# Attention kernel: W_out summed onto y one batch later, the mask in the reciprocals, X in two fp32r parts

**Profile.** The page is one execution under the profiler, slowest core; times in us unless marked ns, Lnnn a source line. Parts: engine busy times, 40 slices in busy tenths (PEclk is TensorE's granted clock), DMA queues, the critical chain, the costliest instruction groups (busy, mean ns, idle before and its releaser), DMA issues.

```text
span 430.1 us, 18552 instructions
## 1 busy us (share of the span) xinstructions
PE 407.9 (95%) x7857; PEld 310.2 (72%) x7857; DVE 323.5 (75%) x588; ACT 276.1 (64%) x644; POOL 272.8 (63%) x263
## 2 busy tenths in 40 slices
PE   8899999999999999999899999999999899999993
PEld 3677768777687777768677787777768677786752
DVE  8976567887688688777777677788767767786784
ACT  8795756758476685756667576685757567575440
POOL 5735565774576767477575665866567575667573
PEclk9999999999999999999999999999999999999999
DMA  7734546447554454745547565364845545553302
GB/s 218 292 106 131 195 156 226 159 133 253 174 205 169 158 203 141 253 137 174 196 121 242 176 189 188 107 232 157 253 156 174 206 142 192 180 197 130 133 32 100
DMA packets 29626, 75.12 MB, mean 175 GB/s; under 512 B 4392, under 2 KB 8872, under 8 KB 29544
## 3 DMA queue, kind: packets, MB, share of 16 engines
q1 hardware_dynamic: 29544, 73.93, 51.0%
HBM read 51.70 MB, written 10.42 MB: 144 GB/s over the span
## 4 chain that ended last, share of the span: by engine, by line
PE 81%; DVE 7%; ACT 6%; issue 4%; POOLq 0%; ACTq 0%; DVEq 0%; POOL 0%
PE sc L1070 15%; PE pv L1102 8%; PE dn L1118 7%; PE misc L987 7%; PE misc L937 6%; PE misc L947 6%; PE misc L978 6%; PE misc L938 5%; PE misc L939 4%; PE mx L1060 3%; PE sc L1084 3%; PE mx L1056 3%; ACT PT L591 3%; DVE R L673 3%; PE misc L953 2%
## 5 line engine op out<-in xcount | busy, mean ns | idle before, releaser
L429 POOL TENSOR_TENSOR mex<-nmx,i2b 128x512 bf16<-128x512 bf16 x127 | 133.9, 1075 | 103.3 <-DVE nmx L806 103.3
L591 ACT ACTIVATE PT<-sc,nb 128x256 f32<-128x256 f32 x256 | 109.2, 476 | 83.4 <-PE sc L1084 82.9
L806 DVE TENSOR_REDUCE nmx<-mx 128x8 bf16<-128x512 f32 x128 | 81.9, 682 | 17.2 <-PE mx L1060 16.5
L1070 PE MATMUL sc<-Qz,ks 64*64 64x128 f32 x2048 | 70.9, 275 | 0.5 <-ACT Qz L534 0.3
L1070 PEld LDWEIGHTS sc<-Qz,ks 64*64 64x64 f32 x2048 | 55.2, 132 | 14.1 <-issue 13.0
L442 POOL TENSOR_TENSOR Odl<-On,Odh 128x512 fp32r<-128x512 f32 x30 | 40.9, 1364 | 26.5 <-DVE Odh L831 26.5
L1102 PEld LDWEIGHTS pv<-PT,Vz 128*32 128x32 f32 x2048 | 32.4, 109 | 28.4 <-ACT PT L591 18.5
L1102 PE MATMUL pv<-PT,Vz 128*32 128x64 f32 x2048 | 45.6, 223 | 3.9 <-ACT PT L591 3.6
L303 POOL TENSOR_TENSOR Gl<-G,Gh 128x512 fp32r<-128x512 f32 x32 | 40.0, 1271 | 4.4 <-DVE Gh L841 4.4
L1118 PE MATMUL dn<-PT,third 128*32 128x128 f32 x1024 | 40.9, 274 | 2.0 <-DVE Kz L784 0.9
L437 POOL TENSOR_TENSOR R<-R,Y 128x512 f32<-128x512 f32 x30 | 38.3, 1277 | 4.6 <-DVE R L673 4.6
(11 more groups left out here) (138 smaller groups left out, 815.0 us busy)
## 6 DMA issues: line engine op xcount, KB each, us to landing
XT<-xT_in SPq DMA_DIRECT2D x16, 512.0 KB, 5.9
GT<-gT_in SPq DMA_DIRECT2D x16, 512.0 KB, 6.7
X<-x_in SPq DMA_DIRECT2D x16, 512.0 KB, 3.4
rbs<-kept SPq DMA_DIRECT2D x31, 256.0 KB
G<-g_in SPq DMA_DIRECT2D x15, 512.0 KB, 4.1
maskb<-mask_in SPq DMA_DIRECT2D x15, 512.0 KB, 4.7
Qz<-qs SPq DMA_DIRECT2D x60, 128.0 KB, 3.2
y_out<-R SPq DMA_DIRECT2D x15, 512.0 KB, 5.6
```

The costliest lines, as they stand in the source:

```text
L429: nc.gpsimd.tensor_tensor(mex[:, n % 2, r], nmx[:, n % 2, r, :, None].to_broadcast([C, 2 * HR, CH]), i2b[:, None, :].to_broadcast([C, 2 * ...
L591: nc.scalar.activation(PT[:, n % 2, c].rearrange("p (r a) q -> p r (a q)", r=RG), SC[:, :, C * c:C * c + C], ACT.Exp, bias=nb[:, col:col + ...
L806: nc.vector.tensor_reduce(nmx[:, n % 2, r, :], MX[r][:].rearrange("p (h k) -> p h k", k=CH), AX_X, ALU.max, negate=True).then_inc(mx_taken, 1)
L1070: ins = pe.matmul(SC[o, r, C * c:C * c + C], ks[k, par, tokens(s, c)], slots(Qz[par][k, :, tokens(s, c)], e), start=(c == 0), stop=False, ...
```

**Timings so far.**

- time, median of 3 runs: 432.04 us (430.51 to 433.64)
- the profiled execution's time: 432.01 us
- its span: 430.1 us
- TensorE busy: 407.9 us (95%)
- VectorE busy: 323.5 us (75%)
- ScalarE busy: 276.1 us (64%)
- GpSimd busy: 272.8 us (63%)
- chain that ended last, by engine: TensorE 81%, VectorE 7%, ScalarE 6%, issue 4%

**Task.**

```python
res_p2r = xca(heads(rgb, wq_rgb), heads(geo, wk_point), heads(geo, wv_point)) @ proj_p2r.T
res_r2p = xca(heads(geo, wq_point), heads(rgb, wk_rgb), heads(rgb, wv_rgb)) @ proj_r2p.T
y = transpose(rgb + res_p2r) + transpose(geo + res_r2p)
...
scores = einsum('bnqhd,bnkhd->bnhqk', qh, kh) * scale + where(km > 0, 0.0, NEG)
out = einsum('bnhqk,bnkhd->bnqhd', softmax(scores), vh).reshape(N, T, C)
out = (out @ W_out.T + b_out).transpose(0, 2, 1) * masks + y
return (out - mean(out)) * rsqrt(var(out) + EPS)
```

**Patch.**

- y of a batch is no longer made in the batch's last quarter and copied to SBUF. It is made one batch later, in the same PSUM group as the W_out product of that batch (`out0`, `out1`), and VectorE adds the masked bias on the way out. GpSimd's sum of the two is gone.
- The mask is multiplied into the reciprocals of the row sums (a new 128x128 VectorE product, `mask_recips`, with a new small load per batch).
- X is rounded to fp32r by ScalarE (`high_x`), the rest subtracted by GpSimd (`split_x`); WYX is split likewise on VectorE. The product by X is then three fp32r passes in place of one float32 product. The last batch keeps the float32 product.
- Gh and Gl get a third buffer, WYG, WYX and their parts a second. The orders of work on ScalarE and VectorE and the places of the listed products change.

```diff
-PLACE = {0: ["bo", "V0", "M", "k0", "k1"], 1: ["A", "V1", "q0", "S"], 2: ["QA", "wo0", "q1", "wo1", "PM"], 3: ["y0", "y1"]}
+PLACE = {0: ["bo", "V0", "M", "k0", "k1"], 1: ["A", "V1", "q0", "S"], 2: ["q1", "QA", "out0"], 3: ["PM", "out1"]}
+PLACE_LAST = {0: ["M"], 1: ["A", "out0", "S"], 2: ["QA", "out1", "PM"], 3: ["y0", "y1"]}
...
# GpSimd
-            def tail(at, j):
...
-                nc.gpsimd.tensor_tensor(r, r, Y[:, nxt(at), HALF * j:HALF * j + HALF], ALU.add).then_inc(added, 1)
+            def split_x(at, j):
+
+                past(pool, x_high, at, 1, 0, 1)
+                cols = slice(HALF * j, HALF * j + HALF)
+                nc.gpsimd.tensor_tensor(Xl[:, cols], X[:, cols], as32(Xh[:, cols]), ALU.subtract).then_inc(x_split, 1)
...
+                if back:
+                    split_x(before(at), 0)
                 spread_max(at, 2)
                 if back:
+                    split_x(before(at), 1)
                     split_od(before(at), 1)
...
                 spread_max(at, 3)
-                if back:
-                    tail(at, 0)
-                    tail(at, 1)
...
# ScalarE
-                if name in ("y0", "y1"):
-                    j = int(name[1])
-                    past(act, added, at, 2, -2, j + 1)
-                    nc.scalar.copy(Y[:, at.par, HALF * j:HALF * j + HALF], src[:]).then_inc(out_sem(at, name), 1)
+            def high_x(at):
+
+                past(act, x_in, at, 16, 0, 16)
+                if at.b() > 0:
+                    wait_use(act, misc_ready, at, "out1", 1)
+                nc.scalar.copy(Xh[:], X[:]).then_inc(x_high, 1)
...
-                exps(at, 1, 1)
+                exps(at, 1, 1, 2, 3)
                 if more:
                     evict_v(at, 1)
-                exps(at, 1, 2, 3)
-                if more:
                     evict_q(at, 0)
                     narrow_q(at, 0)
...
-                exps(at, 3, 0, 1, 2)
-                if not is_last(at):
-                    layer0(at, "y0")
-                exps(at, 3, 3)
-                if not is_last(at):
-                    layer0(at, "y1")
+                exps(at, 3, 0, 1, 2, 3)
+                if more:
+                    high_x(at)
...
# VectorE
-                masked(at, R[:], j)
...
+                src = take(dve, at, f"out{j}")
+                cols = slice(HALF * j, HALF * j + HALF)
+                nc.vector.scalar_tensor_tensor(out=R[:, cols], in0=maskb[:, cols], scalar=bo[:], in1=src[:],
+                                               op0=ALU.mult, op1=ALU.add).then_inc(out_sem(at, f"out{j}"), 1)
...
+                    if not is_last(at):
+                        nc.vector.tensor_copy(WXh[:, at.par], WYX[:, at.par]).then_inc(wx_high, 1)
+                        past(dve, wx_high, at, 1, 0, 1)
+                        nc.vector.tensor_tensor(WXl[:, at.par], WYX[:, at.par], as32(WXh[:, at.par]), ALU.subtract).then_inc(wx_split, 1)
...
+            def mask_recips(at, j):
+
+                past(dve, rden_done, at, 2, 0, j + 1)
+                past(dve, mrc_in, at, 16, 0, 16)
+                nc.vector.tensor_tensor(rc[:, j], rc[:, j], mrc[:, j], ALU.mult).then_inc(rc_masked, 1)
...
                 maxima(at, 3)
                 if back:
                     tail(at, 0)
+                if is_last(at):
                     tail(at, 1)
-                layer0(at, "PM")
+                    layer0(at, "PM")
...
                 if more:
                     maxima(following(at), 0)
+                    layer0(at, "PM")
+                    if back:
+                        tail(at, 1)
                 if more and has_front(following(at)):
                     high_g(following(at))
...
# TensorE
-                    product(dst[:], WYh[:], WYl[:], Gh[:, at.par, cols], Gl[:, at.par, cols], stop=False)
-                    ins = pe.matmul(dst[:], WYX[:], X[:, cols], start=False, stop=not is_last(at))
...
+            def layer0_out(dst, at, cols):
...
+                if is_last(at):
+                    past(pe, x_in, at, 16, 0, 16)
+                    evicted(pe, at, "PM")
+                    pe.matmul(dst, WYX[:, at.par], X[:, cols], start=True, stop=False)
+                else:
+                    past(pe, wx_split, at, 1, 0, 1)
+                    past(pe, x_split, at, 2, 0, cols.stop // HALF)
+                    product(dst, WXh[:, at.par], WXl[:, at.par], Xh[:, cols], Xl[:, cols], stop=False)
+                past(pe, wy_split, at, 1, 0, 1)
+                n = turn_of(at)
+                product(dst, WYh[:, at.par], WYl[:, at.par], Gh[:, n, cols], Gl[:, n, cols], start=False, stop=False)
...
-                dst = put(pe, at, f"wo{j}")
+                dst = put(pe, at, f"out{j}")
+                layer0_out(dst[:], before(at), slice(HALF * j, HALF * j + HALF))
                 past(pe, od_split, at, 2, -1, j + 1)
-                product(dst[:], WOh[:], WOl[:], Odh[:, j], Odl[:, j]).then_inc(ready_sem(at, f"wo{j}"), 1)
+                product(dst[:], WOh[:], WOl[:], Odh[:, j], Odl[:, j], start=False).then_inc(ready_sem(at, f"out{j}"), 1)
```

More of the change, by code:

```diff
@@ L30 @@
 AX_X = mybir.AxisListType.X
-PLACE = {0: ["bo", "V0", "M", "k0", "k1"], 1: ["A", "V1", "q0", "S"], 2: ["QA", "wo0", "q1", "wo1", "PM"], 3: ["y0", "y1"]}
-ORDER = [name for s in range(NQ) for name in PLACE[s]]
+PLACE = {0: ["bo", "V0", "M", "k0", "k1"], 1: ["A", "V1", "q0", "S"], 2: ["q1", "QA", "out0"], 3: ["PM", "out1"]}
+PLACE_LAST = {0: ["M"], 1: ["A", "out0", "S"], 2: ["QA", "out1", "PM"], 3: ["y0", "y1"]}
 FRONT = ["q0", "q1", "k0", "k1", "V0", "V1"]
@@ L36 @@
 WARM = 6
-BACK = ["wo0", "wo1"]
+BACK = ["out0", "out1"]
 OUTS = {"V0": 2, "V1": 2}
@@ L42, with placed @@
 QT = HALF // 2
+def placed(b):
+    return PLACE_LAST if b == B - 1 else PLACE
 def names_of(b):
@@ L50, in names_of, with program @@
         return []
-    return [name for name in ORDER if name not in ELSEWHERE and not (b == 0 and name in BACK) and not (b == B - 1 and name in FRONT)
-            and not (b > 0 and name == "bo")]
-def program(nc, x, g, xT, gT, mask, mask_ck, w_first, w_second, w_third, wo, out):
+    order = [name for s in range(NQ) for name in placed(b)[s]]
+    return [name for name in order if name not in ELSEWHERE and not (b == 0 and name in BACK) and not (b > 0 and name == "bo")]
+def program(nc, x, g, xT, gT, mask, mask_ck, mask_rc, w_first, w_second, w_third, wo, out):
     with ExitStack() as ctx:
@@ L66, in program @@
         G = sb("G", [C, 2, T])
-        Gh, Gl = sb("Gh", [C, 2, T], F32R), sb("Gl", [C, 2, T], F32R)
+        Gh, Gl = sb("Gh", [C, 3, T], F32R), sb("Gl", [C, 3, T], F32R)
         X = sb("X", [C, T])
+        Xh, Xl = sb("Xh", [C, T], F32R), sb("Xl", [C, T], F32R)
         XT, GT = sb("XT", [C, T]), sb("GT", [C, T])
@@ L108, in program @@
         QAsb = Asb
-        WYG, WYX = sb("WYG", [C, C]), sb("WYX", [C, C])
-        WYh, WYl = sb("WYh", [C, C], F32R), sb("WYl", [C, C], F32R)
-        Y = sb("Y", [C, 2, T])
+        WYG, WYX = sb("WYG", [C, 2, C]), sb("WYX", [C, 2, C])
+        WYh, WYl = sb("WYh", [C, 2, C], F32R), sb("WYl", [C, 2, C], F32R)
+        WXh, WXl = sb("WXh", [C, 2, C], F32R), sb("WXl", [C, 2, C], F32R)
         qs = sb("qs", [C, T])
@@ L125, in program @@
         PT = sb("PT", [C, 2, CQ, HP, CH])
-        rc = sb("rc", [C, 2, 2 * CH])
+        rc, mrc = sb("rc", [C, 2, 2 * CH]), sb("mrc", [C, 2, 2 * CH])
         rbs = sb("rbs", [C, 2, HALF])
@@ L131, in program @@
         R = sb("R", [C, T])
-        maskb, last_mask = sb("maskb", [C, T]), sb("last_mask", [C, T])
+        maskb, last_mask = sb("maskb", [C, T]), G[:, 1]
         stats, last_stats = sb("stats", [C, 2, 6]), sb("last_stats", [C, 4, 6])
@@ L162, in program @@
         wy_high, wy_split = sem("wy_high"), sem("wy_split")
+        x_high, x_split = sem("x_high"), sem("x_split")
+        wx_high, wx_split = sem("wx_high"), sem("wx_split")
         misc_ready = [sem("misc_ready0"), sem("misc_ready1")]
@@ L178, in program @@
         normalised = sem("normalised")
-        rden_done = sem("rden_done")
-        last_mask_in, masked_first = sem("last_mask_in"), sem("masked_first")
+        rden_done, mrc_in, rc_masked = sem("rden_done"), sem("mrc_in"), sem("rc_masked")
+        last_mask_in = sem("last_mask_in")
         last_pv, last_raw, last_rb, last_norm = sem("last_pv"), sem("last_raw"), sem("last_rb"), sem("last_norm")
@@ L184, in program @@
         od_high, od_split = sem("od_high"), sem("od_split")
-        added = sem("added")
         stats_done, aggr_done, ve_done, rstd_done = sem("stats_done"), sem("aggr_done"), sem("ve_done"), sem("rstd_done")
@@ L247, in nxt, with turn_of @@
             return (at.par + 1) % 2
+        def turn_of(at, shift=0):
+            return at.b(shift) % 3
         def batches(body):
@@ L301, in split_g @@
             eng.wait_ge(g_high, 2 if at.b() < 0 else 1 if at.b() == 0 else at.b(2))
-            n, cols = nxt(at), slice(HALF * j, HALF * j + HALF)
```

(101 more changed lines are left out.)

**Effect.** Run time went up by 15.8%.

The changed kernel takes 500.55 us (median of 4 runs, 499.01 to 504.39), against 431.58 us for the kernel before on the same chip: a ratio of 1.158, 95% interval 1.152 to 1.163. It is slower by 69 us.

The account below looks back on a forecast made before the run. TensorE was taken to bound the kernel (busy 95% of the span, 81% of the chain of waits); 5.1 + 6.2 + 3.6 = 14.9 us off 432.0 gives 417, plus a microsecond for new waits: 418 us, range 410 to 427.

Parts of the forecast that it names:

- The step that failed: Outside TensorE: everything else moves between engines with slack, VectorE gaining four small operations per batch; no time was added for it.
- The rival named: TensorE waits for both X splits ahead of GpSimd's maxima spreads: 41 us more, 458 us; slower by over 1%: 0.07.
- Three fp32r passes in place of one float32 product: Product of X on TensorE: 0.69 us replace 0.86 per half, saving 5.1 us over the fifteen batches that change.
- The wait between the two W_out groups: Merging W_out into y's group empties two waits: 2.7 us in 13 places, 6.2 us with 0.27 us refill each.
- The wait for the exponentials: Value products on TensorE: finishing all exponentials before the value eviction should take away most of 3.6 us of waits.
- The claim that a whole quarter lies between two uses of a bank: PSUM banks in the new order: a whole quarter between two uses, given with the 6.2 us W_out saving.

**Why the prediction was wrong.**

The forecast was 418 us (410 to 427) and a gain of 3%; the kernel took 500.55 us, 16% more.

**The main cause.** The reciprocals of the row sums go through DRAM and back, 7 to 8 us a trip in the changed kernel. VectorE works its queue in order, and the change put the product that needs them back (On by rbs) ahead of the second W_out eviction and of PM's sums and splits (PM is the product that gives WYG and WYX), which used to cover the trip. VectorE stood 58.3 us at that product (11.6 us before), with the next batch's maxima, PM and the second eviction behind it. Trip and queue closed into a loop of 30.1 us per batch where a batch had taken 25.7. With the product (and the rounding that follows it) alone moved back behind that work the kernel took 457.8 us: 43 of the 69 us came back, and the waits fell to 2.3 us. VectorE's busy time fell by 18.3 us with it, 16.2 of them at the rounding of WYX.

**The step that failed** was the sentence "Everything else moves between engines with slack ... VectorE gains four small operations per batch." With it the forecast put the cost of VectorE's new work and new order at nothing. Slack was read from busy shares: VectorE was busy 75%. An engine that works in order and waits for a transfer has no such slack; its busy time plus the waits that its order exposes is what counts. The four operations weren't small either. The mask products took 18.0 us and the split of WYX 23.8 us (19.4 + 4.4), and the unchanged scaling of the output grew by 13.1 us. With the mask products left out the kernel took 484.5 us. With the split of X undone it took 464.8 us, but that kernel also loads X later, which alone gave 482.9 us. With the product moved back the split of X cost about 8 us more (444.3 us, a single run, against 436.5, X loaded late in both). The single gains overlap, since all are cut from one loop.

**Why the scaling grew.** The scaling of the output took 1747 ns in place of 813. In the changed kernel GpSimd's first subtraction of X runs in the same moment. GpSimd's timeline:

```profile
227.53 1.27 POOL L458 TENSOR_TENSOR Xl<-X,Xh 128x512 fp32r<-128x512 f32 x1
...
247.53 1.32 POOL L452 TENSOR_TENSOR Odl<-On,Odh 128x512 fp32r<-128x512 f32 x1
```

VectorE's timeline:

```profile
227.60 1.75 DVE L728 TENSOR_SCALAR R<-R,mv,rstd 128x1024 f32<-128x1024 f32 x1 [0.94 <-POOL rstd L464]
...
247.64 1.29 DVE L763 CAST WXh<-WYX 128x128 fp32r<-128x128 f32 x1
```

Each of these two VectorE instructions starts just after GpSimd's and ends only behind it. The rounding of WYX took 1.29 us here and 0.22 us on average with the normalising product and X's load both moved back. The Trainium skill, page "SBUF — State Buffer", section "SBUF: two separate sides", says that VectorE and GpSimd share a pair of ports, and that for VectorE's two-port modes, or two inputs in SBUF, the one who comes second waits until the other's instruction is over. The traces agree in the main: the delays end with GpSimd's instruction. The scaling ended 0.55 us after it, less than the 0.81 us that it takes alone, so part of it had run before.

**The rival named** was TensorE waiting for GpSimd's spreads behind the two subtractions (458 us, at 1.36 us each; they took 1.49). The sign was right and the mechanism wrong: the waits of TensorE put down to GpSimd's subtractions are 0.7 us, in one place, none is put down to its spreads, and GpSimd itself waited for VectorE, 152.9 us ahead of the spreads, against 103.3 before. The subtractions did harm beside VectorE's instructions, which were longer there.

**The transfers** were not in the forecast. X's load was moved ahead of the transfers of Qz (the next batch's queries, spread) in SyncE's order; these took 5.1 us from issue to landing in place of 3.2, and TensorE waited 16.7 us for them. With the load alone moved behind the spread the kernel took 482.9 us (and 3.2 us for Qz); with the normalising product moved as well, 444.3 us.

**The terms that were right** are small. Three fp32r passes in place of one float32 product were to spare TensorE 5.1 us; with the product and X's load moved back its busy time was 401.7 us, against 407.9 before and 406.7 with the float32 product put back as well, so about 5 us are borne out. The wait between the two W_out groups, priced at 6.2 us with its refills, vanished, though in the changed kernel TensorE waited 2.3 us in 6 places for the second eviction at the next batch's M, which takes that bank; the refills weren't measured. The wait for the exponentials fell from 3.6 to 1.8 us. But with both moves TensorE waited 12.3 us for VectorE's transposition and 10.6 us for its eviction of V0 in their stead, so the 6.2 us of work that it was spared (401.7 against 407.9) were no gain. The claim that a whole quarter lies between two uses of a bank missed V0 and k0: the product k0 takes V0's bank with one product between them, as before the change, and V0's eviction was now late on VectorE.

**The clock** went with TensorE's stalls: 0.968 on average against 0.998, with TensorE's busy time at 421.0 us. In one batch a granted clock of 0.53 over 3 us followed 2.7 us in which TensorE worked 0.67 us. Moving X's load alone took the waits for Qz away and left the average clock at 0.967, with stalls for VectorE of up to 2.2 us; it came back to 0.998 only with the product moved as well. The Trainium skill, page "TensorE: Matmul & The Clock Gate", section "Part 1: The HAM clock gate", names 1.2 GHz for an idle engine and 2.4 for a busy one; the 0.53 after the stall agrees with the lower.

**What stays open.** With the product moved back and the split of X undone the kernel still took 436.5 us, 1.0075 of the kernel before (1.003 to 1.012). Its batches in the middle run at the old rate (25.7 us each), and its start is 1.5 us shorter. The loss lies at the end: from the thirteenth of VectorE's fourteen scalings of the output to the end of the span it is 56.0 us, against 49.4 before. There TensorE waits 3.0 us for the last batch's X, which is now loaded within that batch, and the float32 product of X that follows takes 1.97 us in place of 0.86, in a stretch at a granted clock of 0.58. No run loads this X earlier, so what that would give is not shown. That the stretched instructions lose their time at the shared ports was argued from the overlaps and from the run without the split, not measured by itself.

**What to carry to other kernels.**

Before work is given to an engine with a low busy share, follow its queue in order and ask what covers each transfer that it waits for: an instruction that waits for a round trip holds all that stand behind it. If the next departure of that trip stands behind it too, the trip and all the work from that instruction to the next departure add up to a lower bound for the loop, and each operation added there costs its full time in every round (here 16 us for 18.0 us of mask products). The same holds for the queue that issues transfers: a load moved ahead of a short urgent one delays it (here the queries' transfers landed after 5.1 us in place of 3.2).

**What was not expected of the hardware.**

- The same VectorE scaling of 128x1024 took 1747 ns beside a GpSimd subtraction and 812 ns without it, and a 128x128 rounding 1.29 us in place of 0.22. The kernel before had such a rounding already, at 1014 ns.
- A stall of about two microseconds of TensorE was followed by 3 us at a granted clock of 0.53, in which the 32 score passes took 1.98 us, not 1.10.
- The trip of 64 KB to DRAM and 256 KB back took 2.0 + 5.9 us with X's load issued 0.7 us behind the way back. With that load behind the transfers of Qz the way back took 4.3 to 5.2 us.
